# Key product after the tails and output products, and a new VectorE order, in a cross-attention loop

### Which function is being tuned?

```python
x = x + _L2_xattn_ref(_layernorm(x), ctx, ctx, mask, Wq, bq, Wk, bk, Wv, bv, Wo, bo)
# q, k, v = x @ Wq + bq, ctx @ Wk + bk, ctx @ Wv + bv, split into 16 heads of 8
# scores = q k^T / sqrt(8), masked; a = softmax(scores); out = (a v) @ Wo + bo
```

### Which lines change?

On TensorE, the keys product of n+2 moves from right after attend to after turn_tails and output. On VectorE, own_head, keep_tails and add move from behind the kT bias and the probT copy to ahead of them; sum_heads stays last. In layer 1 there are no keys in this loop, so only VectorE's order changes. The number and size of all instructions stay the same.

```diff
@@ TensorE, slot(n, c, k)
                     if inside(n - 2):
                         attend(n - 2, (c - 2) % 4, k if c >= 2 else k - 1)
-                    if inside(n + 2) and KA is None:
-                        keys(n + 2, c, k)
                     if c == 1 and inside(n - 5):
                         turn_tails()
                     if c == 2 and inside(n - 6):
                         output(k - 1)
+                    if inside(n + 2) and KA is None:
+                        keys(n + 2, c, k)
                     if inside(n + 2):
                         bank_free(n + 2, c, k)
@@ VectorE, slot(n, c, k)
                     if inside(n + 1):
                         maxima(n + 1, (c + 1) % 4, k if c < 3 else k + 1)
+                    if inside(n - 2):
+                        own_head(n - 2, (c - 2) % 4, k if c >= 2 else k - 1)
+                    if c == 1 and inside(n - 5):
+                        keep_tails(k - 1)
+                    if c == 2 and inside(n - 6):
+                        add(k - 1)
                     if inside(n + 2) and KA is None:
                         keys(n + 2, c)
                     if inside(n - 1):
                         keep_turned(n - 1, (c - 1) % 4)
-                    if c == 1 and inside(n - 5):
-                        keep_tails(k - 1)
-                    if c == 2 and inside(n - 6):
-                        add(k - 1)
-                    if inside(n - 2):
-                        own_head(n - 2, (c - 2) % 4, k if c >= 2 else k - 1)
                     if inside(n - 2):
                         sum_heads(n - 2, (c - 2) % 4)
```

### What does the profiler show before the change?

The page is one execution under the profiler, slowest core; times in us unless marked ns, Lnnn a source line. Parts: engine busy times, 40 slices in busy tenths (PEclk is TensorE's granted clock), DMA queues, the critical chain, the costliest instruction groups (busy, mean ns, idle before and its releaser), DMA issues. The chain is left out here.

```text
span 3589.9 us, 78060 instructions
## 1 busy us (share of the span) xinstructions
PE 3004.6 (84%) x23287; PEld 2030.5 (57%) x23287; DVE 2506.3 (70%) x7688; ACT 2032.2 (57%) x6297; POOL 1887.3 (53%) x2012
## 2 busy tenths in 40 slices
PE   6989698899998988678999987878772778969967
PEld 5769534477776875445777752333341447736645
DVE  7876777789997763446888877989876123457863
ACT  5545505699996553126777755555530125569954
POOL 4640203678886960445666647888850531217820
PEclk9999899999998999789999998989885888978989
DMA  3210002322221000221111114444430229800000
GB/s 107 85 38 0 6 1 86 117 85 85 85 85 38 1 7 15 74 56 36 35 36 35 36 31 150 141 136 141 141 141 4 34 41 253 200 8 2 2 7 23
DMA packets 142313, 233.86 MB, mean 65 GB/s; under 512 B 28652, under 2 KB 104718, under 8 KB 141431
## 3 DMA queue, kind: packets, MB, share of 16 engines
q1 hardware_dynamic: 133944, 221.59, 20.7%
q0 software_dynamic: 8128, 9.45, 1.5%
HBM read 200.42 MB, written 13.71 MB: 60 GB/s over the span
## 5 line engine op out<-in xcount | busy, mean ns | idle before, releaser
L3239 PE MATMUL l2a_pY<-l2a_hc,ident 128*128 128x512 f32 x512 | 275.3, 677 | 89.6 <-POOL l2a_hc L3158 55.4
L2488 POOL TENSOR_TENSOR l2x_att_prob<-l2x_att_prob,l2x_att_rs 128x1024 f32<-128x1024 f32 x128 | 242.6, 1895 | 158.9 <-DVE l2x_att_rs L2707 158.9
L3128 POOL TENSOR_TENSOR l2a_dbu<-l2a_dx,l2a_BC 128x1024 f32<-128x1024 f32 x128 | 298.7, 2356 | 21.2 <-PE l2a_pY L3239 10.6
L2488 POOL TENSOR_TENSOR l1x_att_prob<-l1x_att_prob,l1x_att_rs 128x1024 f32<-128x1024 f32 x128 | 242.6, 1895 | 80.3 <-DVE l1x_att_rs L2707 80.3
L3256 ACT ACTIVATE l2a_pA<-l2a_dl,l2a_A 128x512 f32<-128x512 f32 x256 | 174.5, 689 | 188.1 <-DVE l2a_pH L3362 112.6
L2660 ACT ACTIVATE l2x_att_prob<-l2x_att_prob,l2x_att_nmx 128x257 f32<-128x257 f32 x512 | 252.8, 498 | 1.3 <-DVE l2x_att_nmx L2702 1.3
L2660 ACT ACTIVATE l1x_att_prob<-l1x_att_prob,l1x_att_nmx 128x257 f32<-128x257 f32 x512 | 252.8, 498 | 0.7 <-DVE l1x_att_nmx L2702 0.6
L3239 PEld LDWEIGHTS l2a_pY<-l2a_hc,ident 128*128 128x128 f32 x512 | 103.6, 211 | 253.0 <-issue 120.5
L3362 DVE TENSOR_TENSOR_SCAN l2a_pH<-l2a_pA,l2a_dbu 128x512 f32<-128x512 f32 x192 | 224.8, 1216 | 23.4 <-POOL l2a_dbu L3128 12.3
L2702 DVE CUSTOM_DVE_ANT_0 l1x_att_prob<-l1x_att_pS,l1x_att_mask 128x257 f32<-128x257 f32 x512 | 187.4, 422 | 8.2 <-PE l1x_att_pS L2578 3.8
L2702 DVE CUSTOM_DVE_ANT_0 l2x_att_prob<-l2x_att_pS,l2x_att_mask 128x257 f32<-128x257 f32 x512 | 183.2, 413 | 3.9 <-PE l2x_att_pS L2578 3.7
(11 more groups left out here) (765 smaller groups left out, 9010.8 us busy)
## 6 DMA issues: line engine op xcount, KB each, us to landing
l2a_BC<-l2a_rows SPq DMA_DIRECT2D x128, 512.0 KB, 3.8
l3x_att_ctn<-ctx_n SPq DMA_DIRECT2D x32, 576.0 KB, 11.8
l0x_att_kvs<-ctx_t SPq DMA_DIRECT2D x32, 514.0 KB, 3.5
l1x_k_xin<-ctx_t SPq DMA_DIRECT2D x32, 514.0 KB, 3.5
l1x_att_ctx<-ctx_t SPq DMA_DIRECT2D x128, 128.5 KB, 2.1
l1x_att_kT<-l1x_KA SPq DMA_DIRECT2D x128, 128.5 KB, 2.2
l2x_att_ctx<-ctx_t SPq DMA_DIRECT2D x128, 128.5 KB, 2.1
l3x_att_ctx<-ctx_t SPq DMA_DIRECT2D x32, 514.0 KB, 9.7
```

Source lines behind the costliest of these rows:

```text
L2488: pool.tensor_tensor(p, p, bc(rs[:, b, :], 2, LAST), ALU.mult).then_inc(scaled, 1)
L3128: pool.tensor_tensor(dbu[:, u % 3], dx[:, g % 2], bc(BC[:, u % RING, 0, :], 1, NC), ALU.mult).then_inc(dbu_made, 1)
L3239: last = pe.matmul(pY[c][:, :], env.ident[:, :], hc[:, u % 3, c, :], start=False, stop=n == NS - 1)
```

### How long did it take before?

| | us |
|---|---|
| median of 3 (lowest, highest) | 3591.71 (3591.12, 3601.45) |
| the profiled execution's own time, and its span | 3591.71, 3589.9 |
| layer 1 cross-attention, 715 to 1110: PE, DVE, ACT, POOL busy of 395.00 | 393.86, 366.41, 364.15, 315.22 |
| layer 2 cross-attention, 1638 to 2112: PE, DVE, ACT, POOL busy of 474.00 | 459.28, 410.88, 368.77, 315.28 |
| in that stretch of layer 2: turning the tails, L2560 PE MATMUL, x248 (8 for each of 31 times) | 8.2 |
| in the same: own_head, L2739 DVE, x124 | 42.5 |

### What was predicted before the run?

The prediction took layer 2's cross-attention as bound by a TensorE-VectorE loop (keys, kT bias, scores) and layer 1's TensorE as busy nearly throughout. Its terms, 13 + 7 + 1.5 = 21 us, added to 3591.7 gave 3613 us, range 3601 to 3622.

### Did it help?

The edit cost 0.68% of the run time.

| | before | after |
|---|---|---|
| median, us (11 runs each; lowest, highest) | 3595.37 (3590.43, 3604.77) | 3618.21 (3611.49, 3633.76) |
| ratio after / before, 95% interval | | 1.0068 [1.0053, 1.0085] |
| profiled execution: span, us | 3589.9 | 3612.5 |
| layer 1 attention, first scores product to last, us | 394.8 | 394.9 |
| layer 2 attention, first scores product to last, us | 473.3 | 494.1 |

The kernel became slower by 0.68%, about 3595 x 0.0068 = 24 us (the medians differ by 22.8 us). In the traces the span grew by 22.6 us, and 20.8 us of that lie in layer 2's cross-attention. Layer 1's did not change.

What follows compares the result with a forecast made beforehand.

Steps and rivals of the forecast that it cites:

- The main cause: Layer 2's cross-attention: output product and turned tails, placed ahead of the keys, lose their shelter; 13 us and 7 us.
- The latency from keys to scores: Layer 2, slot with no extra product: keys, VectorE's bias into kT, then next scores take 1.48 us.
- The output product, predicted 0.40 us a slot: Layer 2, one slot in four: 0.44 + 1.48 - 1.52 = 0.40 us in series, 32 times, 13 us.
- That kT would start no later after the keys: Layer 2, VectorE's new order: kT should start no later after the keys than before; no cost charged.
- The turned tails, predicted 0.20 to 0.26 us a slot: Layer 2, another slot of the four: tails lose the same shelter, 0.2 to 0.26 us, 32 times, 7 us.
- VectorE's idle time is not worth anything here: Layer 2: own_head fills 54.3 us idle before kT, but that ends with TensorE's keys, so filling it brings nothing.
- Layer 1, predicted 1 to 2 us: Layer 1's output slot: add makes VectorE wait for the output product before copying probT, 0.05 us, 32 times.
- The sum, predicted 21 us: Whole kernel: 13 + 7 + 1.5 = 21 us slower, giving 3613 us; slower had chance 0.84.
- The strongest rival: Layer 2: VectorE's backlog after kT sets the slot; 42.5 us off, 20 us added, 3569 us; faster had 0.06.
- this model: Layer 2: work behind the keys is sheltered by the keys-to-scores latency, 1.48 us; work ahead of them stands in series.

### Why was the prediction right?

**The main cause.** A slot is one turn of the loop over the 128 batches. In layer 2, one slot in four has an output product and one has the turned tails. The change put both ahead of the keys product. From the start of the keys it takes 1.36 to 1.48 us, by way of VectorE's bias (kT), until the next scores can start. The two products had filled that latency and now stand in front of it. With TensorE's new order alone the kernel took 3615.07 us against 3597.20 us (ratio 1.0058 [1.0035, 1.0081]); the tails slot went from 3.71 to 3.90 us and the output slot from 3.77 to 4.15 us. That is (0.19 + 0.38) x 32 = 18 us of the 21 us found in the stage with the full change. The stage itself grew by 15.8 us in that run: 17.0 us behind its first eight slots, while those took 1.2 us less than before; TensorE's granted clock, 0.50 in the stage's opening and 1.00 behind it, rose after 5.2 us in place of 10.4 us.

**The latency from keys to scores: right, but 0.1 us too long for the slot where it was used.** The prediction took 1.48 us from the start of the keys to the start of the scores when nothing else fills it, as read in a slot with no extra product. That slot still has it, and the tails slot after the change has 1.46 us. Behind an output product it is less: with TensorE's new order alone it was 1947.10 - 1945.71 = 1.39 us in one output slot and 1.36 us in the median, since kT could start 0.64 us after the keys had started, in place of 0.74 us. With the full change the output slot shows 1936.14 - 1934.66 = 1.48 us (1.45 us in the median) only because VectorE's new order adds 0.09 us.

**The output product, predicted 0.40 us a slot: right in size, partly by luck.** With only the output product ahead of the keys and VectorE's order unchanged, the slot grew by 0.38 us, and the kernel took 3606.36 us, ratio 1.0031 [1.0013, 1.0048]. But the prediction charged 0.44 us for the product and 1.48 us for the latency behind it. With TensorE's new order alone the product took 1945.71 - 1945.16 = 0.55 us up to the keys, and the latency 1.39 us: the two misses, 0.11 us up and 0.09 us down, cancel. The rows show where the 0.1 us went: of the two, the one right behind attend (the sums over the keys) is the longer. The output product's first half shows 0.49 us there against 0.38 us behind the keys, and the keys show 0.60 us behind the output product against 0.70 us behind attend. Why that is so was not tried. In the full change the slot grew by 4.24 - 3.77 = 0.47 us.

**That kT would start no later after the keys: missed.** The other 0.09 us of the output slot is VectorE's new order. In this slot own_head, the masking of an earlier batch's result, also waits for the output product, and kT now stands behind it and the add. kT started 0.13 us after the end of the keys, against 0.04 us with TensorE's order alone. Times 32 it is 3 us. How much such a wait can cost was seen with VectorE's new order alone, where the output product still came behind the keys: in an output slot of median length own_head waited for 1.11 us, the last 0.55 us of them with the keys already there, the slot was 0.90 us longer than before, and the kernel took 3646.79 us, ratio 1.0145 [1.0128, 1.0161]. The Trainium skill's page "PSUM — Partial Sum Buffer", section "Engine vs sequencer instructions", says that the queues of VectorE, ScalarE and GpSimd are strictly first in, first out. The trace agrees: kT began only 0.46 us after own_head did (1954.23 against 1953.77), 1.01 us after the end of its own input.

**The turned tails, predicted 0.20 to 0.26 us a slot: at the low end.** The slot grew from 3.71 to 3.90 us, so by 0.19 us. Before, keys to tails to values to scores took 1.47 us, which had filled the latency of 1.46 us just exactly, with no wait shown, so the whole of the tails' step was exposed. The step is the 0.19 us from the start of the tails to the start of the next product, not the 0.26 us that TensorE shows as busy with them.

**VectorE's idle time is not worth anything here: right.** The change cut the idle time ahead of kT from 54.3 to 18.7 us, and the slots with no extra product and with the 257th values kept their 3.72 and 3.70 us (3.71 after). VectorE waited for the next scores instead, 27.8 us ahead of the maxima where it had been 3.7 us. That idle time had ended with TensorE's product, so VectorE's work was not what the slot waited for.

**Layer 1, predicted 1 to 2 us: nothing.** The stage took 394.8 us before and 394.9 after, all four slot medians the same. TensorE was busy there almost throughout, and own_head's earlier place did not help, as predicted. own_head does wait for the output product there now, as the waits of the kernel after show:

```profile
DVE l1x_att_own L2742 <- PE l1x_att_pO L2610: 18.0, 31, 0.6
```

This is 0.58 us each time, and the slots did not get longer by it; no keys hang on it.

**The sum, predicted 21 us: close, in part because its errors cancel.** In the stage it was 20.8 us, made up of about 12 us for the output product, 6 us for the tails and 3 us for kT's later start, which the prediction had at nothing; the 1.5 us that it had for layer 1 did not appear, and the two products were put 2 us too high.

**The strongest rival, that VectorE's backlog sets the slot, so that filling its idle time gives 42.5 us back: refuted** by the same unchanged slots, and by VectorE's new order alone, which brought no slot below the length it had before.

**The opposite move agrees, but gave more than this model says.** With the keys ahead of attend and VectorE's order as before the kernel took 3572.25 us, ratio 0.9936 [0.9920, 0.9953], and the stage 447.8 us, 25.5 us less, where the model of the latency allowed for about 11. Of this, 3.7 us came in the first eight slots, where TensorE's clock rose 1.4 us into the stage in place of 10.4 us. In the slot with the 257th values, values to scores shrank from 0.71 to 0.54 us: part of the latency had been open there too, though the profile shows that time as "issue" and not as a wait for kT. The waits of TensorE's weight loads show it. In the kernel before:

```profile
PEld l2x_att_pS L2578 <- issue: 25.7, 66, 0.6
```

With the keys ahead of attend:

```profile
PEld l2x_att_pS L2578 <- issue: 1.4, 4, 0.4
```

The rest of the gain comes with the new neighbours of the products on TensorE (turns to the next product 0.93 in place of 1.02 us in every slot, and other distances that shrank or grew): 0.10 us in the slot with no extra product and 0.20 us in the tails slot. Why these distances differ was not tried.

### What carries over to other kernels?

When a product's result has to go through another engine and come back, what stands behind that product on TensorE is free up to the round trip (1.36 to 1.48 us here), and what stands ahead of it is paid nearly in full; so issue the product first and put the small odd jobs behind it. Moving an instruction into an engine's idle gap helps only if that engine ends something late; look at what ended the gap, and at every wait the moved instruction brings along in the rare slots, since whatever stands behind it in that engine's queue inherits that wait. And measure by slot: four medians told 0.09 us apart where the totals of two kernels had overlapping intervals, and where the stages' lengths also held a clock that rose sooner or later.

### What did the runs show of the hardware?

- An "issue" gap ahead of a weight load can be a wait on another engine. In the kernel before, the loads for the scores had 25.7 us of it; with the keys earlier 1.4 us were left.
- The distance between two products on TensorE depends on what they are: from the start of eight turns to the next product it was 1.02 us to attend and 0.93 us to the keys product. Behind attend the keys product showed 0.70 us, behind the output product 0.60 us.
- TensorE's clock rose at different times in the opening of layer 2's attention. Up to the rise its granted clock was 0.50, the level of 1.2 GHz, behind it 1.00, that of 2.4 GHz. The kernel before had 10.4 us of the stage at the lower level, the one with only the output product moved 1.6 us, and their first eight slots took 30.2 and 27.7 us. In both the stage's first scores, at the lower level, took 1.24 us; why the rise came sooner in one of them was not tried. In the kernel before (from:to us, length, busy time by engine, granted clock, share of DMA, GB/s), and the scores of one batch within the first stretch:

```profile
1638.00:1648.30 10.30, 9.00 (x44) 6.15 (x44) 5.56 (x27) 6.87 (x21) 5.57 (x7) 0.50 0.13 40
1648.40:1654.00 5.60, 5.24 (x56) 3.78 (x54) 3.98 (x16) 5.28 (x20) 2.42 (x3) 1.00 0.08 24
1645.70 1.24 PE L2578 MATMUL l2x_att_pS<-l2x_att_kT,l2x_att_qb 32*128 32x257 f32 x8
```

The same scores with only the output product moved, at the full clock:

```profile
1645.65 0.71 PE L2578 MATMUL l2x_att_pS<-l2x_att_kT,l2x_att_qb 32*128 32x257 f32 x8 [0.28 <-DVE l2x_att_kT L2712]
```
